# A three-layer graph network: more tiles gathered by column copies, one-hots in three buffers, node numbers read in place

## The edit

Five things change together. ScalarE's columns of a tile are spread over 6 slots in layer one and 4 later (33 and 49 tiles), VectorE's over 24 and 7 (8 and 28 tiles). The node numbers of a tile are read into registers from raw_src, which stays in SBUF, in place of small buffers that a DMA filled per tile. One-hots have three buffers. The type matrices of a pair of slots are applied, and its windows added, about two slots later (LAG = 4 in place of 2). The semaphores count up over a layer and are set back at its end, where before each was taken and given back; TensorE's matmuls of the next slot, not ScalarE, free the ring slot and the one-hot buffer.

```diff
+HOTS = 3
+LAG = 4
-COLUMNS = {"act": (GT - 2, (8, 5)), "dve": (GT - 3, (24, 9))}
+COLUMNS = {"act": (GT - 2, (6, 4)), "dve": (GT - 3, (24, 7))}
-TURN_1, LAND_1, USE_1 = 4, 6, 10
+TURN_1, LAND_1, USE_1 = 5, 8, 12
...
-        onehot = sb("onehot", [P, 2, GT, KEYS], F32)
+        onehot = sb("onehot", [P, HOTS, GT, KEYS], F32)
...
+        def numbers_of(tile, e, n):
+
+            return raw_src[tile % P:tile % P + 1, tile // P, e:e + n]
...
-            def copy_columns(n, columns):
+            def copy_columns(n, tile, columns):
...
-                    if e == 0:
-                        act.wait_ge(act_idx_in[b], act.snap(idx_of[b]))
-                        act.sem_inc(act_step, 1)
-                        take(act, act_step)
                     if e % reads == 0:
-                        sources[:] = columns_at(act, act_row_idx[0:1, b, e:e + reads])
+                        sources[:] = columns_at(act, numbers_of(tile, e, reads))
...
-            def evacuate(q, kind):
+            def evacuate(q):
...
-                take(act, a_full[a])
-                act.sem_inc(oh_free[a], 1)
-                act.sem_inc(ring_free[q % FREES], 1)
-                if any(OWNERS[kind].get((q + G) * GT + t) == "sync" for t in range(GT)):
-                    act.sem_inc(sync_slot_free, 1)
-                if q % 2 == 0:
-                    take(act, sums_free[b])
-
+                act.wait_ge(summed, q + 1)
...
-                take(pe, oh_full[b])
-                if b == 0:
-
-                    take(pe, a_free)
+                pe.wait_ge(weighed, q + 1)
+                if q >= 2:
+                    pe.wait_ge(sums_in, q - 1)
...
-                                           onehot[:, b, t, :], start=True, stop=True)
-                ins.then_inc(a_full[b], 1)
+                                           onehot[:, q % HOTS, t, :], start=True, stop=True)
+                    if q >= 1 and t < GT - 1:
+                        read_before(q, kind, t, ins)
+                ins.then_inc(summed, 1)
+
+            def read_before(q, kind, t, ins):
+
+                if t == 0:
+                    ins.then_inc(onehots_read, 1)
+                if t == 1:
+                    ins.then_inc(ring_free[(q - 1) % FREES], 1)
+                if t == 2 and any(OWNERS[kind].get((q - 1 + G) * GT + i) == "sync" for i in range(GT)):
+                    ins.then_inc(sync_slot_free, 1)
...
                         if q == NQ - 2:
+                            apply_types(q // 2 - 1, kind)
                             apply_types_of_last(q)
...
-                        elif q % 2 == 1:
-                            apply_types(q // 2, kind)
+                        elif q % 2 == 0 and 2 <= q < NQ - 2:
+                            apply_types(q // 2 - 1, kind)
```

More of the change, by code:

```diff
@@ L157, in rgcn @@
         passes = sb("passes", [1, 4], I32)
-        row_idx = sb("row_idx", [1, 2, P], I32)
-        act_row_idx = sb("act_row_idx", [1, 2, P], I32)
+        raw_src = sb("raw_src", [P, RAW, P], I32)
         act_cols = sb("act_cols", [D, 2, P], F32)
-        dve_row_idx = sb("dve_row_idx", [1, 2, P], I32)
         dve_cols = sb("dve_cols", [D, 2, P], F32)
         ring = sb("ring", [P, G, GT, D], F32)
-        onehot = sb("onehot", [P, 2, GT, KEYS], F32)
+        onehot = sb("onehot", [P, HOTS, GT, KEYS], F32)
         oh_cell = sb("oh_cell", [P, 2, CELLS, GT], BF16)
@@ L190, in rgcn @@
             iota_i = sb_early("iota_i", [P, P], I32)
-            raw_src = sb_early("raw_src", [P, RAW, P], I32)
             raw_dst = sb_early("raw_dst", [P, RAW, P], I32)
@@ L276, in rgcn @@
         sync_step = sem("sync_step")
-        sync_idx_in = pair("sync_idx_in")
         sync_rows_in = pair("sync_rows_in")
-        act_idx_in = pair("act_idx_in")
         act_cols_ready = sem("act_cols_ready")
@@ L282, in rgcn @@
         act_cols_in = sem("act_cols_in")
-        dve_idx_in = pair("dve_idx_in")
         dve_cols_ready = sem("dve_cols_ready")
@@ L290, in rgcn @@
         block_free = [sem(f"block_free{i}") for i in range(BANKS)]
[L291 to L296, removed]
+        weighed = sem("weighed")
+        onehots_read = sem("onehots_read")
+        summed = sem("summed")
+        sums_in = sem("sums_in")
+        applied = sem("applied")
         added = sem("added")
-        o_full = pair("o_full")
-        o_free = pair("o_free")
         r_full_act = pair("r_full_act")
@@ L399, in load_weights @@
                 sp.sem_inc(w_ready, 1)
-            idx_of = [sp.alloc_register(f"sync_idx_done{b}") for b in range(2)]
             rows_of = [sp.alloc_register(f"sync_rows_done{b}") for b in range(2)]
-            for reg in idx_of + rows_of:
+            for reg in rows_of:
                 sp.reg_mov(reg, 0)
[L406 to L409, removed]
+            sp.wait_ge(src_in, 16 * 3)
             def gather_rows(source, kind):
@@ L414, in gather_rows @@
                     take(sp, sync_pass_open)
-                    row_numbers(tiles[0], 0)
                     for n, tile in enumerate(tiles):
                         b, q, t = n % 2, tile // GT % G, tile % GT
-                        if n + 1 < len(tiles):
-                            row_numbers(tiles[n + 1], (n + 1) % 2)
-                        rows_before, idx_now = sp.snap(rows_of[b]), sp.snap(idx_of[b])
+                        rows_before = sp.snap(rows_of[b])
                         sp.reg_add(rows_of[b], rows_of[b], P * 16)
@@ L424, in gather_rows @@
                             sp.wait_ge(sync_rows_in[b], rows_before)
-                        sp.wait_ge(sync_idx_in[b], idx_now)
-                        sp.sem_inc(sync_step, 1)
-                        take(sp, sync_step)
+                            sp.sem_inc(sync_step, 1)
+                            take(sp, sync_step)
                         if tile >= G * GT:
@@ L430, in gather_rows @@
                         for e in range(0, P, LOADS):
-                            node = load_value(sp, row_idx[0:1, b, e:e + LOADS], 0, N - 1,
+                            node = load_value(sp, numbers_of(tile, e, LOADS), 0, N - 1,
                                               "the graph's edges join its nodes")
@@ L722, in weigh @@
             def weigh(q, t):
-                b, col = q % 2, q * GT + t
+                b, col = q % HOTS, q * GT + t
+                if t == 0 and q >= HOTS:
+                    dve.wait_ge(onehots_read, q - HOTS + 1)
                 ins = nc.vector.tensor_scalar(
@@ L728, in weigh @@
                 if t + 1 == GT:
-                    ins.then_inc(oh_full[b], 1)
+                    ins.then_inc(weighed, 1)
             def add_out(windows, q, t):
@@ L739, in _ @@
             sources = []
-            def copy_columns(n, columns):
+            def copy_columns(n, tile, columns):
                 b, reads = n % 2, READS["dve"]
                 for e in columns:
-                    if e == 0:
[L746 to L749, removed]
                     if e % reads == 0:
-                        sources[:] = columns_at(dve, dve_row_idx[0:1, b, e:e + reads])
+                        sources[:] = columns_at(dve, numbers_of(tile, e, reads))
                     ins = nc.vector.tensor_copy(dve_cols[:, b, e:e + 1], sources[e % reads])
@@ L756, in land_columns @@
             def land_columns(n, tile):
-                take(dve, dve_cols_turned)
+                dve.wait_ge(dve_cols_turned, n + 1)
                 nc.vector.tensor_copy(ring[:, tile // GT % G, tile % GT, :], turned_cols("dve", n, 1))\
                   .then_inc(dve_cols_in, 1)
-            idx_of = [dve.alloc_register(f"dve_idx_done{b}") for b in range(2)]
-            for reg in idx_of:
-                dve.reg_mov(reg, 0)
             windows = []
@@ L777, in slot @@
                         which_bucket(lo, hi)
-                if 2 <= q < NQ + 2:
-                    if q % 2 == 0:
-                        windows[:] = [out_t[:, bass.ds(start, WIN)] for start in load_bases(dve, (q - 2) * GT, 2 * GT)]
+                done = q - LAG
+                if done >= 0:
+                    if done % 2 == 0:
+                        windows[:] = [out_t[:, bass.ds(start, WIN)] for start in load_bases(dve, done * GT, 2 * GT)]
                         for window in windows:
                             dve.lower_ap(window)
[L783 to L790, removed]
+                    here = windows[done % 2 * GT:(done % 2 + 1) * GT]
+                    if done % 2 == 0 or done == NQ - 1:
+                        dve.wait_ge(applied, done // 2 + 1 + (done == NQ - 1))
                 for t in range(GT):
@@ L793, in slot @@
                         weigh(q + 2, t)
-                    if q >= 2:
-                        add_out(here, q - 2, t)
+                    if done >= 0:
+                        add_out(here, done, t)
                     if look and t == 1:
@@ L799, in slot @@
                                 nc.vector.tensor_copy(ring[:, tile // GT % G, tile % GT, :],
```

(77 more changed lines are left out.)

## What the kernel has to compute

```python
def _rgcn_layer(x, src, dst, edge_type, W, W_root, b):
    out = x @ W_root + b
    x_src = x[src]
    for r in range(R):
        mask = (edge_type == r).astype(x.dtype)
        agg = jax.ops.segment_sum(x_src * mask[:, None], dst, num_segments=n)
        cnt = jax.ops.segment_sum(mask, dst, num_segments=n)
        out = out + (agg / jnp.maximum(cnt, 1.0)[:, None]) @ W[r]
    return out
...
for i in range(L):
    h = _rgcn_layer(h, src, dst, edge_type, Ws[i], W_roots[i], bs[i])
    if i < L - 1:
        h = jax.nn.relu(h)
x = _layernorm(x + h, axis=-1, eps=1e-05)
```

## Where the time went without the edit

| | before |
|---|---|
| median of 3 runs | 3008.66 us (3004.59 to 3009.03) |
| profiled execution | 3002.83 us, span 3001.0 us |
| GpSimd busy | 2196.2 us, 73% |
| TensorE matmuls busy | 2000.6 us, 67% |
| ScalarE busy | 1827.2 us, 61% |
| VectorE busy | 1571.1 us, 52% |
| granted TensorE clock, mean | 0.808 |

### Its profile

How to read it: one execution, slowest core, us unless ns; L and a number is a source line. 1 busy time by engine, 2 the same in 40 slices (tenths; PEclk the granted TensorE clock), 3 DMA queues, 4 the chain that set the end, 5 groups by cost and what they waited for, 6 DMA issues and landing times. The chain is left out here.

```text
span 3001.0 us, 92645 instructions
## 1 busy us (share of the span) xinstructions
PE 2000.6 (67%) x12798; PEld 1812.3 (60%) x12798; DVE 1571.1 (52%) x12509; ACT 1827.2 (61%) x14142; POOL 2196.2 (73%) x2318
## 2 busy tenths in 40 slices
PE   7887877777777566656566556666666666666656
PEld 5577766666666455555566556545655555555556
DVE  6555555555444345555555555535555555555554
ACT  2266666666554266666666666626766666666653
POOL 6777777777777577777777777757777777777773
PEclk7588899999888787778777777778777777778878
DMA  3111111111111311111111111131111111111132
GB/s 107 52 55 55 56 56 56 55 56 56 55 56 54 87 55 56 55 56 55 56 56 55 56 55 56 55 88 56 56 56 55 56 55 56 55 55 55 55 98 67
DMA packets 113862, 178.74 MB, mean 60 GB/s; under 512 B 43242, under 2 KB 73336, under 8 KB 113256
## 3 DMA queue, kind: packets, MB, share of 16 engines
q0 software_dynamic: 73696, 151.08, 17.7%
q1 hardware_dynamic: 39252, 21.65, 2.6%
q10 hardware_dynamic: 308, 0.08, 0.0%
HBM read 163.03 MB, written 9.60 MB: 58 GB/s over the span
## 5 line engine op out<-in xcount | busy, mean ns | idle before, releaser
L503 POOL DMA_INDIRECT ring<-node_table,src_t x1516 | 1435.7, 947 | 509.7 <-issue 337.4
L1014 ACT COPY act_cols<-h_t 128x1 f32 x13056 | 1322.8, 188 | 556.6 <-issue 550.4
L1315 PE MATMUL ps_a<-onehot,ring 128*128 128x128 f32 x4992 | 862.3, 326 | 916.3 <-DMA ring<-node_table,src_t 534.8
L1315 PEld LDWEIGHTS ps_a<-onehot,ring 128*128 128x128 f32 x4992 | 741.0, 228 | 1004.8 <-DMA ring<-node_table,src_t 552.5
L725 DVE TENSOR_SCALAR onehot<-iota,key,weight 128x128 f32<-128x128 f32 x2496 | 850.1, 357 | 481.6 <-DVEq L312 480.2
L503 POOL DMA_INDIRECT ring<-in_x,src_t x787 | 757.4, 962 | 251.6 <-issue 182.1
L1331 PE MATMUL ps_o<-sums,w_rel 128*128 128x128 f32 x4944 | 851.9, 346 | 2.2 <-PEq L312 2.2
L752 DVE COPY dve_cols<-h_t 128x1 f32 x6656 | 488.7, 146 | 688.7 <-issue 650.4
L1331 PEld LDWEIGHTS ps_o<-sums,w_rel 128*128 128x128 f32 x4944 | 833.4, 263 | 3.0 <-issue 2.8
L1043 ACT COPY sums<-ps_a 128x512 f32<-128x512 f32 x624 | 360.8, 578 | 302.1 <-ACTq L312 298.9
L737 DVE TENSOR_TENSOR out_t<-out_t,ps_o 128x16 f32 x2496 | 430.0, 172 | 29.4 <-DVEq L312 27.9
(11 more groups left out here) (157 smaller groups left out, 622.0 us busy)
## 6 DMA issues: line engine op xcount, KB each, us to landing
ring<-node_table SPq DMA_DIRECT2D x3328, 0.5 KB
ring<-in_x SPq DMA_DIRECT2D x1664, 0.5 KB
ring<-node_table,src_t POOLq DMA_INDIRECT x1516
ring<-in_x,src_t POOLq DMA_INDIRECT x787
node_table<-ring SPq DMA_DIRECT2D x24, 256.0 KB
out_rows<-ring SPq DMA_DIRECT2D x12, 256.0 KB
act_row_idx<-in_src ACTq DMA_DIRECT2D x102, 0.5 KB
w_rel<-in_L_gnn_Ws SPq DMA_DIRECT2D x3, 512.0 KB
```

The source lines that it names most:

```text
L503: nc.gpsimd.indirect_dma_start(out=ring[:, q % G, t, :], out_offset=None, in_=source, in_offset=bass.IndirectOffsetOnAxis(ap=src_t[:, q * ...
L1014: ins = nc.scalar.copy(act_cols[:, b, e:e + 1], sources[e % reads])
L1315: ins = nc.tensor.matmul(ps_a[b][:, t * KEYS:(t + 1) * KEYS], ring[:, q % G, t, :], onehot[:, b, t, :], start=True, stop=True)
```

## Timing with the edit

Faster: a run takes 0.83% less time than it did.

| | before | after |
|---|---|---|
| median of 3 runs | 3008.66 us (3004.59 to 3009.03) | 2982.01 us (2980.75 to 2985.86) |
| profiled execution | 3002.83 us, span 3001.0 us | 2985.86 us, span 2984.0 us |
| GpSimd busy | 2196.2 us | 2164.3 us |
| ScalarE busy | 1827.2 us | 2171.0 us |
| VectorE busy | 1571.1 us | 1655.4 us |

The kernel became faster by 26.7 us; the ratio is 0.9917, with a 95% interval of 0.9897 to 0.9936.

A forecast was written before the change was run, and what follows sets the result against it. GpSimd's gathers set the pace, with ScalarE's slot of some 4.6 us above GpSimd's 4.46. Taking 10 us off each later layer and 11 off layer one gave 31 us: 2978 us, between 2950 and 3065, chance 0.62 faster.

The forecast's parts named there:

- the number of GpSimd's gathers: GpSimd, every layer's steady part: 9 gathers fewer in layer one, 16 in each later layer, at 1.25 us each: 51 us.
- part of the gain would come back: Layers two and three: 938 us each, 10 less than now, where GpSimd's own floor is 928 and the time now 948.
- that leaves some 4.6 us: ScalarE's slot: 5.17 us, less 0.23 for row-number waits and about 0.3 hidden behind evictions, against GpSimd's 4.46.
- near the same limit: VectorE: a quarter more columns, with 118.5 us of issue gaps beside 91.4 us of copies, bring it near ScalarE's limit.
- the 1.48 us ahead of a tile's first column: ScalarE, tile's head: against 0.55 us at later batches, holds a row-number wait that goes, 0.93 us a tile, 0.23 a slot.
- The prediction's other point for VectorE: VectorE's waits: the third one-hot buffer and the longer lag loosen them; no size given.
- the 11 us forecast for layer one: Layer one: 11 us less, with gathers falling from 787 to 778.
- The price forecast for the other side: ScalarE's slot stays 4.9 us, nothing hides behind evictions: 1002 us a later layer, about 3105 us; chance of slower 0.26.
- The last 12 slots of a layer: End of a later layer, after the 196 slots that columns fill: an estimated 3.5 us a slot.

## Review

### Why the prediction was right, and where it was not

The forecast was 2978 us, 31 us faster; the kernel took 2982 us, 26.7 us faster.

**The main cause is the number of GpSimd's gathers, as forecast.** A gather takes 1.25 us of GpSimd (302.5 + 97.6 us for 320 of them), and inside a layer GpSimd never pauses for more than 0.65 us. Sixteen gathers fewer shortened the gather stretches of layers two and three by 20.2 and 20.8 us. With the column counts of before put back in the new structure, the kernel took as long as before (ratio 1.0003, 0.9994 to 1.0013): without fewer gathers the rest of the change brings nothing. And without the rest of the change the fewer gathers bring a loss: the new counts on the old structure took 3202 us. The Trainium skill, "Perfetto Trace Analysis", section "Identifying the Most-Contended Engine", takes the engine with the highest occupancy for the one to improve. By that ScalarE would be first in the changed kernel, with 318.4 us busy in 400 against GpSimd's 302.5 and VectorE's 229.4. The trace does not agree: GpSimd sets the pace with 0.3 us between its instructions, and VectorE is the follower without slack.

**That part of the gain would come back was forecast, in about the right amount but for the wrong engine; that the amount fits is luck.** Of the 20 us that fewer gathers save in a later layer the forecast gave back 10, because ScalarE would need some 4.6 us a slot against GpSimd's 4.46; the pause behind layer two grew by 14.4 us and the time after the last gather by 11.1. The step that put this on ScalarE, "that leaves some 4.6 us", is mis-sized. With VectorE's columns alone spread over nine slots again, no other engine held ScalarE up, so the slot shows ScalarE's own time: 4.49 us. The layers' ends were then about as short as before (pauses of 24.0 and 25.5 us, 44.4 us after the last gather). With ScalarE's columns alone spread over five slots again the slot stayed at 4.62 us. The 4.64 us of the changed kernel are VectorE's, for which the prediction had no figure and said only that it came "near the same limit". VectorE's six added tiles a layer brought nothing and by the medians cost time: without them the kernel took 2976.28 us, a ratio of 0.9880 (0.9864 to 0.9897), which just touches the interval of the change.

**The reason why the followers keep up was wrong.** The prediction read the 1.48 us ahead of a tile's first column as holding a wait for the loaded row numbers, and credited 0.23 us a slot for it. In the kernel before, that wait was over within 0.1 us; the 1.48 us are the rest of the read of the 16 numbers itself, which took 1.20 us from 1621.37 us on, and the register instructions after it. The new counts alone on the old structure took 3202 us at 5.01 us a slot, with ScalarE full. With the numbers read in place as well, the read could begin under the copies of the tile before, the gap at a tile's head fell from 1.58 to 0.34 us, and the kernel still took 3192 us at 5.07 us a slot. There VectorE was the full one: hardly a wait of its queue was held up by another engine, 0.3 us in 400 in all. So a saving on ScalarE was not a saving in the slot. The prediction's other point for VectorE was that the third one-hot buffer and the longer lag loosen its waits. But in that kernel, with two buffers and the lag of two slots, VectorE had no waits to loosen, and with two buffers the changed kernel kept 4.64 us a slot and took 2993.90 us.

What did shorten VectorE's slot, from 5.07 to 4.64 us, must therefore lie on its own queue. Between these two kernels its idle time that no other engine ended fell from 2.28 to 1.91 us a slot, and its semaphore instructions (those with which a queue waits for another engine or signals it) from 209 to 43 in 400 us. The columns, reads, one-hots and additions of a slot are the same. So the fewer semaphore instructions are the cause that the traces leave; they were not tried alone, and whether VectorE would wait again with a lag of two slots stays open.

**Smaller terms.** Of the 11 us forecast for layer one, the two profiled executions show little: its gathers took 3.9 us less and the pause behind it 2.9 us more. The medians differ by 9.7 us more than these two executions, and where that lies is not shown. The price forecast for the other side, 3105 us at 4.9 us a slot, was a real danger, and too low for the old structure, which shows 5.01 us a slot at 3202 us. The last 12 slots of a layer, put at 3.5 us each by an estimate with no row behind it, go faster: once the columns are done, the changed kernel's TensorE does two slots with their type matrices in about 3.6 us.

### What to carry to other kernels

When one engine sets the pace, the price of an instruction there (here 1.25 us a gather) times the number taken away is the gain, as long as every engine that takes the work over still fits into the shorter step. With VectorE's columns over nine slots they fit, and 29 gathers fewer, worth 36 us, made the kernel 38 us faster (2976.28 against 3014.1 us). For each of these engines add up the busy time and the issue gaps per step, and do not go by the busy share: VectorE, with its register reads between the copies, was full at 57% busy. A deep ring hides a follower that is too slow until the end of a stage, so look for it in the pause there and not in the pace-setter's own rows.

### What the runs showed of the hardware that was not expected

- A ring of 26 slots swallowed arrears of over 100 us a layer without one added wait on GpSimd in the stretch read: 320 gathers in 400 us at 5.01 us a slot as at 4.64 us.
- Reading 16 node numbers into registers took ScalarE 1.02 to 1.21 us in the changed kernel and VectorE 1.10 to 1.37 us, and reading the 8 window starts of two slots took VectorE 0.59 to 0.85 us. The Trainium skill, "DMA: Bandwidth & Descriptors", section "Latency and other measured facts", has about 600 ns as the least for such a load; the shortest loads of the trace, 0.59 us for 8 numbers, agree.
- Such a read can run while the engine still executes earlier instructions, so only a part of it shows as a gap. On ScalarE the gap between two batches of copies was mostly 0.54 to 0.59 us, and right behind an eviction that had not waited it could be as short as 0.20 us. On VectorE the gaps ahead of its copies lasted up to 2.2 us, 1.36 us in the mean (136.3 us in 100).
- In the old structure with the new counts, a DMA issue of 0.45 us, a wait and register instructions stood in ScalarE's queue ahead of a tile's first read. At the head of the tile at 1609.79 us that read began 0.05 us behind the start of an eviction, and the gap was 1.58 us (1.29 and 1.30 us at the next two heads). With the numbers read in place, at the head at 1620.95 us, it began 0.75 us ahead of the eviction, and the gap was 0.34 us. The wait itself was not held up.
- A column copy of 128 elements took ScalarE 0.099 us in a batch (16 in 1.58 us) and VectorE 0.066 us (16 in 1.06 us), so for the copies themselves VectorE is the cheaper engine. With the gaps ahead of them it is the dearer one: 0.157 us a column ((112.0 + 136.3) / 1584) against ScalarE's 0.126 ((273.0 + 76.0) / 2760).
